# Finish of a Fourier layer: order of inverse row steps, channel steps and unit finishes on TensorE, and the PSUM banks that they use

## The chip, the cores and the metric

One Trainium2 chip, all eight cores; each core runs the same program on its own share of the batch. The metric is device time in microseconds, that of the slowest core. TensorE is called PE here, VectorE DVE, ScalarE ACT, GpSimd POOL and SyncE SP, as in the profile.

## The reference, cut to what matters

The part around the change is a Fourier neural operator (FNO) with four layers of width 32 on images of 64 × 64; what follows it (an attention block with an RWKV recurrence and a mixture of experts) is not touched. The input has 128 images, so a core has 16.

```python
x = coords @ fc0_w + fc0_b
x = jnp.transpose(x, (0, 3, 1, 2))
for sw, cw, cb in ((sw0, cw0, cb0), (sw1, cw1, cb1), (sw2, cw2, cb2), (sw3, cw3, cb3)):
    x1 = _spectral_conv(x, sw)                       # rfft2, 20 x 20 modes mixed over channels, irfft2
    x2 = jnp.einsum('bchw,oc->bohw', x, cw) + cb[None, :, None, None]
    x = _gelu(x1 + x2)
x = jnp.transpose(x, (0, 2, 3, 1))
x = _gelu(x @ fc1_w + fc1_b)
return (x @ fc2_w + fc2_b)[..., 0]
```

Everything is in 32-bit floats. The transforms are products with small DFT matrices.

## The kernel before, in words

The kernel is written by hand in engine programs: each engine has one list of instructions in a fixed order, and semaphores tie the lists together. No scheduler moves anything; what stands first in PE's list is issued first.

A layer `l` goes like this. PE takes the forward transform over W (the Y step, line 845, 32 steps) and over H (line 871), mixes the modes over channels (line 897), and the results go through DRAM to come back as V in eight groups, loaded by DMA (`v_first`, `v_loaded[g]`). Then comes the finish, which the change touches. It has three kinds of steps on PE:

- `back_over_h(n)`, n = 0 to 15 (line 913), the inverse transform over H of one sixteenth: two matmuls of 40 × 128 by 40 × 320 into a pair of PSUM banks, `z_pair(n)`. DVE then transposes the pair into `ZS` (`z_turn(n)`, line 1141) and counts it in `z_dve`. A row step may not write its pair before DVE has turned what stood there: it waits on `z_dve`.
- `channels(m)`, m = 0 to 7 (line 924): eight matmuls that start the results of units 2m and 2m+1 in their result banks with the 1 × 1 channel mixing of the layer's input. It counts in `c_ps`, and it waits on `x_ready`, which ACT raises by 2 with each unit's gelu, since a gelu frees the unit's pair of banks.
- `finish(n)`, n = 0 to 15 (line 938): 32 matmuls of 64 × 64 by 64 × 64 that add the inverse transform over W of unit n into its pair of result banks, `OUT_PAIRS[n % 3]`. It waits for `c_ps` and for turns: units 0, 2, 4, 6 need the first four turns of the layer, units 1, 3, 5, 7 the first eight, units 8, 10, 12, 14 twelve, and 9, 11, 13, 15 all sixteen. It counts in `o_ps`.

ACT applies the gelu with bias to each unit as `o_ps` comes (line 1046), in the order of the units, and writes the layer's output over its input. POOL and DVE take half sums of that (`half_sums`, line 265), DVE transposes them (line 1088), and these feed the next layer's Y step. The Y step writes into four single banks in a ring, `Y_RING`; behind the last layer `fc1` (line 983) writes pairs of banks, `FC1_PAIRS`.

A matmul in 32-bit floats goes through the array in two passes, and the trace shows each pass as a row with a weight load of its own: a row step is 4 rows of the trace, a channel step 16, a unit finish 64.

PSUM has eight banks. Before, three pairs of result banks, 0/1, 2/3 and 4/5, go round over the units; the row steps alternate between pairs 6/7 and 4/5 for n under 8 and use only pair 6/7 after that, since pair 4/5 then holds results. So from n = 9 on a row step waits for the turn of the one just before it.

The order of PE's steps is written out at line 954: channel step 0; row steps 0 to 7; then for each n from 0 to 15 finish n, row step 8 + n while there is one, and after each odd n the next channel step.

## Time and profile before

| | |
|---|---|
| median of 3 runs | 600.35 us (597.35 to 603.05) |
| the profiled execution's own time | 598.21 us |
| its span, on the slowest core (7) | 596.2 us |
| spans of the eight cores | 586.4 to 596.2 us |
| granted TensorE clock, mean of a core | 0.907 to 0.930 |
| PE busy | 510.7 us, 86% of the span, 9965 matmul rows |
| DVE, ACT, POOL busy | 48%, 37%, 34% |

The rows further down are of the slowest core. A row of the timeline gives the start, the length, the engine, the line, the operation with its operands, and how many instructions of one kind in a row it stands for; in brackets stand the idle time ahead of it on its engine and what ended that. "issue" means that the engine waited for nothing that the profile shows. Matmuls are pipelined, so a row's length runs a little into the next one's start. A row of the groups by line gives the busy time of all such instructions over the whole span, their mean, and the idle time ahead of them by what ended it.

### The profile page before, as it was taken

The page shows a single profiled execution, that of the slowest core. Times are in us where ns is not written, and L with a number is a line of the kernel's source. Part 1 is how long each engine was busy: PE and PEld are TensorE (multiplying, and loading weights), DVE is VectorE, ACT ScalarE, POOL GpSimd, SP SyncE. Part 2 cuts the span into 40 slices and gives each one's busy share as a digit, 9 for nine tenths or more (in the row PEclk, how much of TensorE's full clock was granted, in tenths as well). Part 3 has the DMA queues.
Part 4 walks back from the last instruction along what each step waited for, and adds up shares of the span by engine and source line. Part 5 has one row for each costly group of instructions (what it writes and reads, how often), then busy time and mean ns, then how long its engine had stood idle before and what let it go on. Part 6 is the DMA issues. An engine that isn't in the chain of part 4 may idle for free.

```text
span 596.2 us, 21386 instructions; the slowest of 8 cores (586.4 to 596.2 us)
## 1 busy us (share of the span) xinstructions
PE 510.7 (86%) x9965; PEld 337.8 (57%) x9965; DVE 287.7 (48%) x417; ACT 223.4 (37%) x326; POOL 201.5 (34%) x117
## 2 busy tenths in 40 slices
PE   7399997978899698889979988997997899986993
PEld 2388872535689454569935556993554422243562
DVE  0364377425466563645754464585540000277567
ACT  2034532324571013358001436700233577652442
POOL 1600420636935144874506397450000000233011
PEclk9599998679999879999975999996799899987997
DMA  5110014100001221000131100003300000000000
GB/s 118 27 51 2 3 25 143 55 5 3 9 3 25 71 87 47 3 9 3 25 97 60 47 3 8 4 24 110 134 4 3 2 1 0 1 0 0 1 1 18
DMA packets 8656, 18.42 MB, mean 31 GB/s; under 512 B 2232, under 2 KB 4408, under 8 KB 8440
## 3 DMA queue, kind: packets, MB, share of 16 engines
q1 hardware_dynamic: 6800, 16.10, 9.0%
q8 instruction: 78, 1.28, 0.9%
q10 hardware_dynamic: 1704, 0.96, 0.8%
q14 instruction: 10, 0.08, 0.0%
q0 software_dynamic: 64, 0.00, 0.0%
HBM read 10.24 MB, written 0.26 MB: 18 GB/s over the span
## 4 chain that ended last, share of the span: by engine, by line
PE 65%; DVE 20%; issue 7%; DMA 5%; ACT 3%; SPq 0%; ACTq 0%; DVEq 0%
PE ps L938 10%; PE ps L924 10%; PE ps L913 9%; PE ps L845 9%; PE ps L871 9%; PE ps L983 5%; DMA modes<-fc_b 3%; PE ps L969 3%; DVE modes L1131 3%; DVE modes L1141 2%; DVE arena L1073 2%; ACT arena L1046 2%; DMA arena<-modes 2%; DVE arena L1088 2%; DVE arena L1141 2%
## 5 line engine op out<-in xcount | busy, mean ns | idle before, releaser
L1046 ACT ACTIVATE arena<-ps,arena 128x1024 f32<-128x1024 f32 x64 | 70.3, 1114 | 188.8 <-PE ps L938 188.8
L280 POOL TENSOR_TENSOR arena<-arena 128x1024 f32<-128x1024 f32 (+1 forms) x52 | 83.3, 1634 | 165.0 <-DMA arena<-sw 89.0
L265 POOL TENSOR_TENSOR modes<-arena 128x1024 f32<-128x1024 f32 x42 | 98.3, 2377 | 52.4 <-ACT arena L1046 40.6
L1023 ACT ACTIVATE modes<-ps 128x320 f32<-128x320 f32 x128 | 61.1, 483 | 38.5 <-PE ps L845 30.9
L845 PE MATMUL ps<-arena 128*64 128x80 f32 x2048 | 72.9, 233 | 2.6 <-DVE arena L1088 2.0
L845 PEld LDWEIGHTS ps<-arena 128*64 128x64 f32 x2048 | 71.6, 138 | 4.1 <-DVE arena L1088 2.5
L1141 DVE STREAM_TRANSPOSE arena<-ps 128x1024 f32<-128x1024 f32 x32 | 40.0, 1250 | 69.0 <-PE ps L913 69.0
L924 PE MATMUL ps<-arena 64*64 64x512 f32 x512 | 67.0, 632 | 7.1 <-ACT arena L1046 4.7
L1088 DVE STREAM_TRANSPOSE arena<-modes 128x1024 f32<-128x1024 f32 x48 | 56.1, 1217 | 15.7 <-PE ps L938 8.0
L913 PE MATMUL ps<-arena 40*128 40x320 f32 x160 | 49.5, 741 | 13.8 <-DMA arena<-modes 9.2
L938 PEld LDWEIGHTS ps<-arena,modes 64*64 64x64 f32 x2048 | 40.6, 154 | 32.3 <-issue 21.1
L871 PEld LDWEIGHTS ps<-arena,modes 128*64 128x64 f32 x1280 | 53.6, 137 | 3.0 <-DVE arena L1116 2.3
L871 PE MATMUL ps<-arena,modes 128*64 128x80 f32 x1280 | 54.7, 233 | 0.0
L938 PE MATMUL ps<-arena,modes 64*64 64x64 f32 x2048 | 45.6, 244 | 8.1 <-issue 5.9
L1141 DVE STREAM_TRANSPOSE modes<-ps 128x1024 f32<-128x1024 f32 x32 | 38.8, 1238 | 26.1 <-PE ps L913 25.9
L938 PEld LDWEIGHTS ps<-arena 64*64 64x64 f32 x2048 | 33.9, 135 | 27.7 <-issue 23.4
L938 PE MATMUL ps<-arena 64*64 64x64 f32 x2048 | 36.4, 222 | 13.3 <-issue 10.2
L1116 DVE COPY arena<-ps 128x320 f32<-128x320 f32 (+1 forms) x48 | 22.7, 482 | 46.0 <-PE ps L871 46.0
L512 POOL TENSOR_TENSOR parts<-arena 128x512 fp32r<-128x512 f32 x2 | 2.5, 1263 | 116.7 <-DVE modes L1148 116.7
L913 PEld LDWEIGHTS ps<-arena 40*128 40x128 f32 x160 | 19.7, 284 | 37.9 <-issue 24.5
L924 PEld LDWEIGHTS ps<-arena 64*64 64x64 f32 x512 | 17.6, 138 | 37.6 <-issue 26.3
L1053 ACT ACTIVATE arena<-ps,arena 128x1024 f32<-128x1024 f32 x32 | 34.0, 1112 | 12.2 <-PE ps L983 12.1
(138 smaller groups left out, 516.9 us busy)
## 6 DMA issues: line engine op xcount, KB each, us to landing
arena<-sw SPq DMA_DIRECT2D x8, 640.0 KB, 5.3
arena<-modes SPq DMA_DIRECT2D x24, 100.0 KB
modes<-modes SPq DMA_DIRECT2D x24, 100.0 KB
arena<-tail_w SPq DMA_DIRECT2D x1, 1804.5 KB, 8.8
arena<-sw SPq DMA_DIRECT2D x4, 320.0 KB, 4.0
modes<-x SPq DMA_DIRECT2D x4, 256.0 KB
arena<-modes SPq DMA_DIRECT2D x16, 50.0 KB
arena<-modes ACTq DMA_DIRECT2D x8, 100.0 KB
```

The lines of the kernel that those rows point to most:

```text
L265: ops.tensor_tensor(halves[e % 6].rearrange("p (h w) -> p h w", w=32), src[:, 0], src[:, 1], ALU.subtract if odd else ALU.add).then_inc(do ...
L280: nc.gpsimd.tensor_tensor(dst, src.to_broadcast([128, 8, Q, CH]), own.to_broadcast([128, 8, Q, CH]), ALU.mult).then_inc(w_spread, 1)
L845: m = mm(o[p:p + 64, :, odd], T[u % 2][:, c0 + p // 64:c0 + 128:2], over_w[:, 80 * odd:80 * odd + 80], start=True, stop=True)
L871: m = mm(bank(F2_RING[n % 4])[p:p + 64, 2 * KR * c:2 * KR * c + 2 * KR], Y[:, c0:c0 + 64], over_h[:, 2 * KR * ri:2 * KR * ri + 2 * KR], st ...
L913: m = mm(o, back_h[rows, :], V[g][rows, VW // 2 * oh:VW // 2 * oh + VW // 2], start=True, stop=True)
L924: ins = mm(bank8(OUT_PAIRS[(2 * m + i) % 3] + g)[cols], cw[rows, rows], xcols(2 * m + g, i)[rows], start=True, stop=False)
L938: m = mm(bank(OUT_PAIRS[n % 3] + g)[cols, 64 * h:64 * h + 64], ZS[o][q, z0:z0 + 127:2], back_w[q, q], start=False, stop=h == 7)
L1023: nc.scalar.activation(dst[:, :, :, 2 * u:2 * u + 2], src, ACT.Identity).then_inc(y_sb, 1)
L1046: nc.scalar.activation(dst, src, ACT.Gelu, bias=cb).then_inc(x_ready, 2)
L1053: nc.scalar.activation(gel[v % 4], pair, ACT.Gelu, bias=fc1_b).then_inc(g_sb, 1)
L1088: nc.vector.transpose(dst, src).then_inc(t_sb, 1)
L1141: nc.vector.transpose(dst, src).then_inc(z_dve, 1)
```

## The change

Three things are written otherwise.

PE's order in the finish: channel step 0 and six row steps (before: eight), finish 0, row steps 6 and 7, finish 1; then for n = 1 to 4 a round of two row steps, channel step n and finishes 2n and 2n+1; then for n = 5 to 7 channel step n and two finishes.

The banks: result pairs are now listed per unit. Units 0 to 9 take turns on pairs 0/1 and 2/3, units 10 to 15 use 4/5, 6/7, 0/1, 2/3, 4/5, 6/7; the row steps alternate between pairs 4/5 and 6/7 throughout. `Y_RING` and `FC1_PAIRS` are turned to match.

The waits: a row step waits for the turn of the row step two before it, always. Channel steps 1 to 4 wait for all gelus up to unit 2m−1 (before: 2m−2); channel steps 5 to 7 for those up to unit 2m−3. Y's first step waits for the gelu of unit 14 and its third for that of unit 15 (before: the third alone, for unit 14); `fc1`'s first three steps wait for later gelus than before.

The instructions of DVE, ACT, POOL and SP keep their order, and the number of PE's stays.

```diff
-        Y_RING, F2_RING, S_RING, Z_PAIRS = (6, 7, 4, 5), (0, 1, 2, 3), (4, 5, 6, 7), (6, 4)
-        OUT_PAIRS = (0, 2, 4)
+        Y_RING, F2_RING, S_RING, Z_PAIRS = (4, 5, 6, 7), (0, 1, 2, 3), (4, 5, 6, 7), (4, 6)
+        OUT_PAIRS = (0, 2) * 5 + (4, 6, 0, 2, 4, 6)
...
-        FC1_PAIRS, FC2_BANK = (6, 2, 4), 0
+        FC1_PAIRS, FC2_BANK = (2, 4, 6), 0
...
         def z_pair(n):
-            return Z_PAIRS[n % 2 if n < 8 else 0]
+            return Z_PAIRS[n % 2]
...
-                        if l and n == 2:
-                            pe.wait_ge(x_ready, l * 32 + 22)
+                        if l and n in (0, 2):
+                            pe.wait_ge(x_ready, l * 32 + 22 + n)
...
                     if n >= 2:
-                        pe.wait_ge(z_dve, l * 16 + (n - 1 if n <= 8 else n))
+                        pe.wait_ge(z_dve, l * 16 + n - 1)
...
                 def channels(m):
-                    if m:
-                        pe.wait_ge(x_ready, l * 32 + 24 + 4 * m - 2)
+                    if m in (1, 2, 3, 4):
+                        pe.wait_ge(x_ready, l * 32 + 24 + 4 * m)
+                    elif m:
+                        pe.wait_ge(x_ready, l * 32 + 24 + 4 * m - 4)
...
-                for n in range(8):
+                for n in range(6):
                     back_over_h(n)
-                for n in range(16):
-                    finish(n)
-                    if n < 8:
-                        back_over_h(8 + n)
-                    if n % 2 and n < 15:
-                        channels(n // 2 + 1)
+                finish(0)
+                back_over_h(6)
+                back_over_h(7)
+                finish(1)
+                for n in range(1, 8):
+                    if n < 5:
+                        back_over_h(6 + 2 * n)
+                        back_over_h(7 + 2 * n)
+                    channels(n)
+                    finish(2 * n)
+                    finish(2 * n + 1)
...
-                pe.wait_ge(x_ready, (144, 148, 150, 152)[v])
+                pe.wait_ge(x_ready, (148, 150, 152, 152)[v])
...
-                    b = OUT_PAIRS[n % 3]
+                    b = OUT_PAIRS[n]
```

How the start of a layer's finish stands on PE, from row step 6 to channel step 1, before (L913 is a row step, two matmuls; L938 a unit finish; L924 a channel step; the names in brackets are the semaphores that a step waits on):

```order
L913 MATMUL ps<-arena 128x16x20 [waits z_dve,v_loaded3]
L913 MATMUL ps<-arena 128x16x20
L913 MATMUL ps<-arena 128x16x20 [waits z_dve,v_loaded3]
L913 MATMUL ps<-arena 128x16x20
L938 MATMUL ps<-arena,modes 64x64 [waits c_ps,z_dve]
L938 MATMUL ps<-arena,modes 64x64 x31
L913 MATMUL ps<-arena 128x16x20 [waits z_dve,v_loaded4]
L913 MATMUL ps<-arena 128x16x20
L938 MATMUL ps<-arena,modes 64x64 [waits c_ps,z_dve]
L938 MATMUL ps<-arena,modes 64x64 x31
L913 MATMUL ps<-arena 128x16x20 [waits z_dve,v_loaded4]
L913 MATMUL ps<-arena 128x16x20
```

The same place on PE after the change, from finish 0 on (the unit finish is now line 940):

```order
L940 MATMUL ps<-arena,modes 64x64 [waits c_ps,z_dve]
L940 MATMUL ps<-arena,modes 64x64 x31
L913 MATMUL ps<-arena 128x16x20 [waits z_dve,v_loaded3]
L913 MATMUL ps<-arena 128x16x20
L913 MATMUL ps<-arena 128x16x20 [waits z_dve,v_loaded3]
L913 MATMUL ps<-arena 128x16x20
L940 MATMUL ps<-arena,modes 64x64 [waits c_ps,z_dve]
L940 MATMUL ps<-arena,modes 64x64 x31
L913 MATMUL ps<-arena 128x16x20 [waits z_dve,v_loaded4]
L913 MATMUL ps<-arena 128x16x20
L913 MATMUL ps<-arena 128x16x20 [waits z_dve,v_loaded4]
L913 MATMUL ps<-arena 128x16x20
```

Finish 0 has moved ahead of row steps 6 and 7, and finish 1, which needs the turns of all eight, now comes directly behind row step 7, where finish 0 and row step 8 stood between; channel step 1 follows in both.

A round on PE before, from channel step 1 on:

```order
L924 MATMUL ps<-arena 64x512 [waits x_ready]
L924 MATMUL ps<-arena 64x512 x7
L938 MATMUL ps<-arena,modes 64x64 [waits c_ps,z_dve]
L938 MATMUL ps<-arena,modes 64x64 x31
L913 MATMUL ps<-modes,arena 128x16x20 [waits z_dve,v_loaded5]
L913 MATMUL ps<-modes,arena 128x16x20
L938 MATMUL ps<-arena,modes 64x64 [waits c_ps,z_dve]
L938 MATMUL ps<-arena,modes 64x64 x31
L913 MATMUL ps<-modes,arena 128x16x20 [waits z_dve,v_loaded5]
L913 MATMUL ps<-modes,arena 128x16x20
```

The same round on PE after (the channel step is now line 926):

```order
L926 MATMUL ps<-arena 64x512 [waits x_ready]
L926 MATMUL ps<-arena 64x512 x7
L940 MATMUL ps<-arena,modes 64x64 [waits c_ps,z_dve]
L940 MATMUL ps<-arena,modes 64x64 x31
L940 MATMUL ps<-arena,modes 64x64 [waits c_ps,z_dve]
L940 MATMUL ps<-arena,modes 64x64 x31
L913 MATMUL ps<-modes,arena 128x16x20 [waits z_dve,v_loaded5]
L913 MATMUL ps<-modes,arena 128x16x20
L913 MATMUL ps<-modes,arena 128x16x20 [waits z_dve,v_loaded5]
L913 MATMUL ps<-modes,arena 128x16x20
```

The two finishes of the round have come together, and so have its two row steps.

## Rows read from the trace of the kernel before

**Rows 1.** Groups of PE by line and form: busy, mean ns, idle before, releasers.

```profile
L924 PE MATMUL ps<-arena 64*64 64x512 f32 x512 | 67.0, 632 | 7.1 <-ACT arena L1046 4.7 <-ACT arena L1011 1.6 <-issue 0.8
L913 PE MATMUL ps<-arena 40*128 40x320 f32 x160 | 49.5, 741 | 13.8 <-DMA arena<-modes 9.2 <-DVE modes L1141 4.0 <-DVE arena L1141 0.3
L938 PE MATMUL ps<-arena,modes 64*64 64x64 f32 x2048 | 45.6, 244 | 8.1 <-issue 5.9 <-PE ps L924 2.2
L938 PE MATMUL ps<-arena 64*64 64x64 f32 x2048 | 36.4, 222 | 13.3 <-issue 10.2 <-PE ps L924 3.1
...
L913 PE MATMUL ps<-modes,arena 40*128 40x320 f32 x96 | 20.0, 493 | 2.3 <-DVE arena L1141 2.3
```

**Rows 2.** Timeline of PE, second layer, rounds from finish 3 on.

```profile
225.45 0.58 PE L938 MATMUL ps<-arena,modes 64*64 64x64 f32 x20 [0.56 <-issue]
...
230.69 0.57 PE L938 MATMUL ps<-arena,modes 64*64 64x64 f32 x18
232.35 0.94 PE L938 MATMUL ps<-arena,modes 64*64 64x64 f32 x46 [1.10 <-issue]
...
233.97 1.95 PE L924 MATMUL ps<-arena 64*64 64x512 f32 x16
236.09 1.19 PE L938 MATMUL ps<-arena,modes 64*64 64x64 f32 x64 [0.18 <-PE ps L924]
237.21 0.81 PE L913 MATMUL ps<-modes,arena 40*128 40x320 f32 x4
...
239.47 0.81 PE L913 MATMUL ps<-modes,arena 40*128 40x320 f32 x4 [0.32 <-DVE arena L1141]
240.21 1.95 PE L924 MATMUL ps<-arena 64*64 64x512 f32 x16
242.33 2.15 PE L938 MATMUL ps<-arena 64*64 64x64 f32 x128 [0.18 <-PE ps L924]
244.81 1.95 PE L924 MATMUL ps<-arena 64*64 64x512 f32 x16 [0.33 <-ACT arena L1046]
```

**Rows 3.** Timeline of PE, second layer, the end of the second half.

```profile
255.66 1.94 PE L924 MATMUL ps<-arena 64*64 64x512 f32 x15 [0.78 <-issue]
257.77 1.91 PE L938 MATMUL ps<-arena 64*64 64x64 f32 x112 [0.17 <-PE ps L924]
261.32 0.47 PE L938 MATMUL ps<-arena 64*64 64x64 f32 x16 [1.64 <-issue]
```

**Rows 4.** DMA queues of the page: packets, MB, share of 16 engines.

```profile
q8 instruction: 78, 1.28, 0.9%
```

**Rows 5.** Timeline of PE, second layer, row step 6 to channel step 1.

```profile
212.63 2.57 PE L913 MATMUL ps<-arena 40*128 40x320 f32 x8 [0.30 <-DVE modes L1141]
215.14 1.91 PE L938 MATMUL ps<-arena,modes 64*64 64x64 f32 x64
216.97 0.81 PE L913 MATMUL ps<-arena 40*128 40x320 f32 x4
...
219.23 0.81 PE L913 MATMUL ps<-arena 40*128 40x320 f32 x4 [0.33 <-DVE arena L1141]
219.97 1.95 PE L924 MATMUL ps<-arena 64*64 64x512 f32 x16
```

**Rows 6.** Timeline of PE, first layer, the gap in finish 3 and channel step 2.

```profile
121.70 0.69 PE L938 MATMUL ps<-arena,modes 64*64 64x64 f32 x11 [2.43 <-issue]
...
123.69 3.69 PE L924 MATMUL ps<-arena 64*64 64x512 f32 x16
```

**Rows 7.** Timeline of DVE, turns of the third layer's Y step.

```profile
266.42 9.13 DVE L1088 STREAM_TRANSPOSE arena<-modes 128x1024 f32<-128x1024 f32 x8 [0.36 <-PE ps L845]
```

**Rows 8.** Window: length, busy (x) of PE, PEld, DVE, ACT, POOL, granted clock, DMA.

```profile
214.00:216.00 2.00, 2.00 (x38) 1.14 (x40) 1.89 (x2) 0.00 (x0) 0.00 (x0) 0.50 0.29 113
```

**Rows 9.** Timeline of PE, third layer, row step 9 and channel step 1.

```profile
321.18 1.44 PE L913 MATMUL ps<-arena 40*128 40x320 f32 x4
322.55 3.66 PE L924 MATMUL ps<-arena 64*64 64x512 f32 x16
```

More of the change, by code:

```diff
@@ L923, in channels @@
                                 rows, cols = (slice(64 * b, 64 * b + 64) for b in (a, a ^ i))
-                                ins = mm(bank8(OUT_PAIRS[(2 * m + i) % 3] + g)[cols], cw[rows, rows],
+                                ins = mm(bank8(OUT_PAIRS[2 * m + i] + g)[cols], cw[rows, rows],
                                          xcols(2 * m + g, i)[rows], start=True, stop=False)
@@ L937, in finish @@
                                 q, cols = slice(64 * g, 64 * g + 64), slice(64 * a, 64 * a + 64)
-                                m = mm(bank(OUT_PAIRS[n % 3] + g)[cols, 64 * h:64 * h + 64],
+                                m = mm(bank(OUT_PAIRS[n] + g)[cols, 64 * h:64 * h + 64],
                                        ZS[o][q, z0:z0 + 127:2], back_w[q, q], start=False, stop=h == 7)
```

## The prediction, made before the changed kernel was run

> **What bounds it now.** I read the page first, then the groups of TensorE (PE) by line with what ended the idle time before each, then PE in order of time through the finish of the second layer, then the same stretch of the other layers and the granted clock. PE carries the span, and what the change touches is PE's finish: 16 inverse row steps over H (`back_over_h`, "row steps" b0 to b15), 8 channel steps (c0 to c7) and 16 unit finishes (f0 to f15) in each of four layers. VectorE (DVE) and ScalarE (ACT) wait for PE there and not the other way round, except in three small places. In the groups [rows 1] the reader is to see what PE waited for, over all four layers together: a row step for the DVE turn just before it, 2.3 us (second-buffer form) and 0.3 us; a channel step for ACT's gelu, 4.7 us; a row step for the first turns, 4.0 us. That is all that more banks and another order can take away. Beside it stand 5.9 and 10.2 us ahead of finishes put down to "issue", where PE waited for nothing that the profile shows.
>
> These gaps are regular. From 225.45 to 232.35 us in the second layer PE ran 20 rows of f3, 4 of b11, 16 of c2, 64 of f4, 4 of b12 and 18 of f5 (the first and the last of them are in [rows 2]): 126 rows. From 255.66 to 261.32 it ran 15 and 112: 127 [rows 3]. The profile's instruction queue moved 78 packets, 1.28 MB [rows 4], 16.4 KB each; over twice the 9965 matmuls (each has its weight load) 1.28 MB is 64 B an instruction, so a packet is 256 of them, about 127 rows and a few waits. I take the gap as PE waiting for its next block of instructions. Its size hangs on what ran in the block before: a channel step and 112 rows of finishes left 1.64 us [rows 3]; a channel step, f2, a row step and 44 rows of f3 left 0.56; with the row step only 18 rows ahead of the end it was 1.10 [rows 2].
>
> **The change part by part.** The number of instructions stays; they move.
>
> *Start of the finish.* Before, b0 to b7 run, then f0, b8, f1, b9, c1. Now b0 to b5, f0, b6, b7, f1, b8, b9, c1. f1 waits for the turns of all eight row steps. Before, f0 and b8 stand between b7 and f1 and cover the turn of b7; now nothing does. What a turn costs from the end of its row step to the first instruction that waits for it, one row pair shows: b8 ends at 217.78 (216.97 and 0.81), and b9, which waited for b8's turn, starts at 219.23 [rows 5]: 1.45 us of PE idle. Against it go the waits of b6 (0.30) and b9 (0.33) [rows 5]: net 0.82. With times: b5 ends at 212.33 (212.63 less 0.30); f0 at the low clock 1.91, b6 and b7 at 1.37 each, to 216.96; idle to 218.41; f1 1.12, two row steps 0.74 each: c1 at 221.01 instead of 219.97, 1.0 later. I take 1.0 in each layer: **+4.0**. Bounds: 0, if the clock is back one unit earlier because f0 stands 2.8 us earlier, and +6, if f1 and both row steps still run at the low clock.
>
> *Three rounds from c1 to c4.* A round without a gap took 6.24 us (233.97 to 240.21): channel step 2.12, finish 1.12, row step 0.74, finish with the wait behind it 1.52, row step 0.74 [rows 2]. Now: channel step 2.12, two finishes 2.15 (242.33 [rows 2]), two row steps 1.4 to 1.48: 5.7, so 0.54 less, twelve times: −6.5. Each channel step now waits for the gelu of the finish that ends two row steps before it; in the second half a gelu comes free one finish (half of 2.15) and 0.33, 1.40 us behind its own, so the two row steps just cover it: 0 to 0.1 us a round. The block gaps do not go. Counted from c0, the boundary that fell 44 rows into f3 falls 48 rows into f3 (c0 and c1 32 rows, b0 to b9 40, f0 to f2 192): right behind f2, with no row step between. A channel step and 112 rows of finishes is just what stood ahead of the 1.64 us one [rows 3], so the first gap of a layer becomes like it; the next has a channel step and two row steps ahead, 0 to 0.4. Four layers: 2.6 (the first, where the gap before is 2.43 [rows 6]) + 3 × 1.65 + 4 × 0.2 = 8.3 against 5.9 now: +2.4. The term: **−4.1**.
>
> *Second half, c5 to c7 and f8 to f15.* Four pairs of banks take away the wait for the gelu, 0.33 us three times a layer [rows 2] (twelve make 4.0 of the 4.7 us [rows 1]). Where the wait stands in the block that ends in a gap, PE only reaches the gap sooner: half is lost. **−2.1**; bounds 0 and −4.0.
>
> *Next layer and fc1.* Y's banks now begin with those of unit 14, so Y's first step waits for its gelu, one finish (1.12) before the end, where 1.40 are wanted: 0.28 us. It counts where the next turns wait for PE [rows 7] and not for DVE's own half sums; I take two such places: **+0.6**, bounds 0 and +1.1 (three layers and fc1).
>
> *Clock.* In each layer PE is granted 0.50 (1.2 GHz) from the wait for V's data until f0, f1 or c1; in the second layer it is still 0.50 at f0's start [rows 8] and back at b8, which took 0.81 [rows 5]. At the low clock a row step takes 1.37 instead of 0.74, a channel step 3.66 instead of 1.95 [rows 2, 9]. In the third layer c1 ran slow throughout [rows 9]. In the first the clock fell again behind the 2.43 us gap, and c2 took 3.69 [rows 6]. The change puts 1.45 us of idle just where it comes back, and gaps of 1.6 us where 0.6 and 1.1 stood. A return put off from f0 to the end of c1 costs 0.8 + 2 × 0.63 + 1.7 = 3.7; a new fall, from a row step through a channel step, 0.63 + 1.7 + 0.4 = 2.8. I take about one such event more over four layers: **+4**, bounds −2 and +13.
>
> The Trainium skill, "TensorE: Matmul & The Clock Gate", section "A second HAM failure mode: psum-queue depth-cycling", says that where a kernel cycles through banks, short idles of PE between groups of matmuls can make the clock go up and down, and that throughput goes by that and not by the time of one matmul. It speaks against the new idle before f1. The first layer's fall behind a gap agrees; whether 1.45 us do it no run here shows. By the rule in full the second rival would be the forecast.
>
> Sum: 4.0 − 4.1 − 2.1 + 0.6 = −1.6 at a fixed clock, +4 for the clock: +2.4 us. The profiled execution took 598.21 (span 596.2 and 2.0 around it), so 600.6; it lies 2.1 under the median of the runs, 600.35. For the median: 602.8, which I round to 603.
>
> **Rivals.** *Faster:* the gaps stay as they are, all 4.0 us of gelu waits go, and the earlier f0 brings the clock back before the third layer's c1 (1.7). 4.0 − 6.5 − 4.0 + 0.6 − 1.7 = −7.6: 592.7. For it: every wait that the change aims at is real [rows 1]. Against: a gap follows the rows before it, and those become quicker.
>
> *Slower:* the idle before f1 holds the clock at 0.50 through c1 in two layers, and the 1.65 us gap in f3 brings it down in two. −1.6 + 2 × 3.7 + 2 × 2.8 = +11.4: 611.8. It decides from the point at which the clock is not back when c1 begins. For it: the third layer now, and the fall in the first. Against: the second layer's clock rose within f0 while short waits stood all about it.
>
> *No change that shows:* the second half's saving is not passed on, since turns for the next layer are led by half sums on POOL and DVE that start from gelus, and no clock event comes: −1.6 + 2.1 = +0.5, 600.9.
>
> **How the numbers follow.** Forecast (599 to 606 of its own) 0.42, slower rival 0.28, no change 0.16, faster rival 0.14. About 1% (594.3 and 606.4) is what a measurement of this kernel can tell from no change. Faster by more than that: most of the faster rival, 0.12. Slower: the slower rival and the upper edge of the forecast, 0.32. Within: 0.56. The range from 594 to 611.5 leaves out most of the first and the top of the second.
>
> **What would show it.** In the profile after: idle of about 1.45 us before f1, put down to DVE's turn; two row steps together at 1.4 us with no wait for a turn; a gap of about 1.65 us some 48 rows into f3; no wait for ACT before c5 to c7; c1 starting about 1 us later behind b0. The forecast is wrong if the gap in f3 is under 1 us, if the idle before f1 is under 0.5, or if the clock in the finish comes back in other places than now in more than one layer.

## The result and the profile after

The changed kernel took 593.95 us in the median (591.97 to 598.29, 17 runs) beside 599.47 us for the kernel before, run beside it (median of 17): a ratio of 0.9909, 95% interval 0.9885 to 0.9932. Two later sets of runs, each with its own runs of before, gave 0.9916 (0.9880 to 0.9951) and 0.9894 (0.9862 to 0.9926). So the change makes the kernel about 0.9% faster, 5.5 us, where 0.4% slower was forecast.

The profiled execution (593.95 us, span 591.2 on core 3, cores 585.4 to 591.2, granted clock 0.901 to 0.907) answers to the rows of before like this. The groups of PE by line and form, with mean ns of one and the idle time ahead by what ended it:

```profile
L926 PE MATMUL ps<-arena 64*64 64x512 f32 x512 | 70.0, 647 | 5.5 <-issue 1.8 <-ACT arena L1018 1.6 <-ACT arena L1053 1.5
...
L913 PE MATMUL ps<-arena 40*128 40x320 f32 x160 | 46.2, 711 | 13.7 <-DMA arena<-modes 9.2 <-DVE modes L1148 4.4
L940 PE MATMUL ps<-arena,modes 64*64 64x64 f32 x2048 | 42.5, 246 | 10.7 <-DVE modes L1148 5.7 <-issue 2.8 <-PE ps L926 2.2
L940 PE MATMUL ps<-arena 64*64 64x64 f32 x2048 | 36.4, 222 | 13.9 <-issue 10.8 <-PE ps L926 3.1
...
L913 PE MATMUL ps<-modes,arena 40*128 40x320 f32 x96 | 17.3, 482 | 0.0
```

Beside [rows 1]: the wait of a row step for the turn just before it is gone (2.3 to 0.0), the channel steps' wait for gelus fell from 4.7 to 1.5, a new wait of 5.7 us for turns stands ahead of finishes, four times 1.42, and the "issue" idle ahead of finishes of the first half fell from 5.9 to 2.8, where I had put it up. That of the second half stayed (10.2, now 10.8).

The timeline of PE in the second layer, from row step 4 to the third round:

```profile
206.80 2.57 PE L913 MATMUL ps<-arena 40*128 40x320 f32 x8 [0.30 <-DVE modes L1148]
209.30 1.99 PE L940 MATMUL ps<-arena,modes 64*64 64x64 f32 x64
211.21 2.50 PE L913 MATMUL ps<-arena 40*128 40x320 f32 x8
215.13 1.98 PE L940 MATMUL ps<-arena,modes 64*64 64x64 f32 x64 [1.42 <-DVE modes L1148]
217.05 2.50 PE L913 MATMUL ps<-arena 40*128 40x320 f32 x8
219.48 3.54 PE L926 MATMUL ps<-arena 64*64 64x512 f32 x16
223.21 2.15 PE L940 MATMUL ps<-arena,modes 64*64 64x64 f32 x128 [0.19 <-PE ps L926]
225.30 1.35 PE L913 MATMUL ps<-modes,arena 40*128 40x320 f32 x8
226.70 1.95 PE L926 MATMUL ps<-arena 64*64 64x512 f32 x16
228.82 2.15 PE L940 MATMUL ps<-arena,modes 64*64 64x64 f32 x128 [0.18 <-PE ps L926]
...
232.30 1.95 PE L926 MATMUL ps<-arena 64*64 64x512 f32 x16
```

The idle before f1 is the predicted one, 1.42 us. A round takes 5.60 us (226.70 to 232.30) where 5.7 was worked out and 6.24 stood before [rows 2]. But f2 and f3 ran as one, with no gap in f3, and c1 took 3.54 us: the clock was still low. The windows of the same stretch say so (length, busy of PE, PEld, DVE, ACT and POOL, granted clock, DMA share, GB/s):

```profile
209.00:211.00 2.00, 2.00 (x66) 1.70 (x64) 1.66 (x2) 0.00 (x0) 0.00 (x0) 0.50 0.78 213
213.00:215.00 2.00, 0.72 (x4) 0.00 (x0) 2.00 (x2) 0.00 (x0) 0.95 (x1) 0.50 0.03 10
221.00:223.00 2.00, 2.00 (x12) 0.25 (x4) 0.00 (x0) 0.00 (x0) 2.00 (x2) 0.56 0.00 0
223.00:225.00 2.00, 1.81 (x121) 1.82 (x121) 0.00 (x0) 0.48 (x1) 0.34 (x1) 1.00 0.35 31
```

In the kernel before, the clock was back at b8 in this layer [rows 5]; now it is 0.50 through f0, the idle and f1, and comes back near the end of c1. Over eight cores and four layers, c1 ran at full clock (under 2.12 us) 17 times out of 32 in the profile of before and 6, 5 and 4 times in the three profiles of the changed kernel. The last gap of the layer is what it was [rows 3]:

```profile
254.18 1.91 PE L940 MATMUL ps<-arena 64*64 64x64 f32 x112 [0.17 <-PE ps L926]
257.73 0.47 PE L940 MATMUL ps<-arena 64*64 64x64 f32 x16 [1.64 <-issue]
```

In the first layer of this core the forecast gap in f3 does stand, at the row that was counted (f2 and 58 rows of f3 are 122), and the clock fell behind it, as before [rows 6]:

```profile
116.11 2.10 PE L940 MATMUL ps<-arena,modes 64*64 64x64 f32 x122 [0.18 <-PE ps L926]
121.05 0.48 PE L940 MATMUL ps<-arena,modes 64*64 64x64 f32 x6 [2.83 <-issue]
...
123.89 3.55 PE L926 MATMUL ps<-arena 64*64 64x512 f32 x16
```

One core can mislead here, so the stages are added up over all eight. A stage runs from the first row of b0 to that of c1, from there to c4, from there to the end of f15, and from there to the next layer's b0 (or the end of the span). In us, summed over the four layers, mean of eight cores; "mean c1" is the time from the first to the last row of channel step 1, over 32 of them (where its waits are split, up to 0.6 us of wait is in it); the last column has the idle times over 0.25 us inside f0 to f7, us a core, and how many there were on eight cores:

| kernel (one profile each) | b0 to c1 | c1 to c4 | c4 to end of f15 | f15 to next b0 | mean c1 | gaps in f0 to f7 |
|---|---|---|---|---|---|---|
| before | 67.4 | 82.0 | 86.1 | 258.3 | 2.63 | 4.35 (38) |
| changed | 71.5 | 75.2 | 84.1 | 260.8 | 3.19 | 1.41 (7) |
| changed, second set | 70.7 | 74.1 | 84.4 | 260.6 | 3.25 | 0.68 (3) |
| changed, third set | 71.0 | 74.1 | 84.3 | 260.4 | 3.31 | 0.71 (4) |
| second finish alone | 67.6 | 80.5 | 82.8 | 261.7 | 2.51 | 3.90 (35) |
| first finish alone | 71.0 | 73.3 | 86.2 | 258.5 | 3.05 | 0.82 (4) |
| changed, old start | 66.3 | 75.1 | 85.5 | 259.1 | 2.92 | 3.50 (18) |
| changed, b8 ahead of f1 | 68.2 | 73.1 | 84.8 | 260.7 | 3.31 | 0.50 (2) |
| the same, third set | 68.5 | 72.7 | 86.6 | 259.5 | 3.12 | 0.66 (3) |
| changed, half sums | 72.0 | 74.4 | 83.8 | 259.7 | 3.22 | 1.13 (6) |
| second finish and half sums | 67.2 | 80.8 | 83.4 | 257.6 | 2.58 | 4.40 (37) |
| b8 ahead and half sums | 68.9 | 73.0 | 86.1 | 259.1 | 3.34 | 0.21 (1) |
| changed, blocks moved | 70.9 | 81.8 | 71.7 | 268.7 | 3.33 | 4.67 (24) |
| changed, PE kept busy | 69.5 | 74.8 | 84.5 | 266.1 | 3.22 | 0.74 (3) |

The kernels of the later rows are those of the experiments below. The means of the three profiles of the changed kernel less before are +3.7, −7.5, −1.8 and +2.3, together −3.3 us on a mean core.

### The profile page after: what moved, and what is told of

Its sections match the earlier page's. It is cut to its first block, busy times and chain, and to the rows that moved or that the text cites. A ratio compares the mean times of both kernels' runs of the same rounds, so it can differ in the third digit from the quotient of the medians.

```text
span 591.2 us, 21386 instructions; the slowest of 8 cores (585.4 to 591.2 us)
## 1 busy us (share of the span) xinstructions
PE 504.7 (85%) x9965; PEld 338.6 (57%) x9965; DVE 286.2 (48%) x417; ACT 222.0 (38%) x326; POOL 201.6 (34%) x117
## 4 chain that ended last, share of the span: by engine, by line
PE 62%; DVE 20%; issue 7%; DMA 5%; ACT 5%; SPq 0%; ACTq 0%; DVEq 0%
PE ps L940 11%; PE ps L926 11%; PE ps L871 9%; PE ps L845 9%; PE ps L913 6%; PE ps L990 5%; ACT arena L1053 5%; DVE modes L1148 4%; DMA modes<-fc_b 3%; PE ps L976 3%; DVE modes L1138 3%; DVE arena L1080 2%; DMA arena<-modes 2%; DVE arena L1095 2%; PE ps L809 1%
## 5 line engine op out<-in xcount | busy, mean ns | idle before, releaser
L1053 ACT ACTIVATE arena<-ps,arena 128x1024 f32<-128x1024 f32 x64 | 69.1, 1113 | 186.8 <-PE ps L940 186.8
L926 PE MATMUL ps<-arena 64*64 64x512 f32 x512 | 70.0, 647 | 5.5 <-issue 1.8
L1148 DVE STREAM_TRANSPOSE arena<-ps 128x1024 f32<-128x1024 f32 x32 | 38.1, 1229 | 64.2 <-PE ps L913 64.2
L913 PE MATMUL ps<-arena 40*128 40x320 f32 x160 | 46.2, 711 | 13.7 <-DMA arena<-modes 9.2
L940 PE MATMUL ps<-arena,modes 64*64 64x64 f32 x2048 | 42.5, 246 | 10.7 <-DVE modes L1148 5.7
L940 PE MATMUL ps<-arena 64*64 64x64 f32 x2048 | 36.4, 222 | 13.9 <-issue 10.8
L1123 DVE COPY arena<-ps 128x320 f32<-128x320 f32 (+1 forms) x48 | 22.7, 482 | 46.0 <-PE ps L871 46.0
L926 PEld LDWEIGHTS ps<-arena 64*64 64x64 f32 x512 | 18.7, 142 | 37.8 <-issue 27.3
L913 PEld LDWEIGHTS ps<-arena 40*128 40x128 f32 x160 | 20.3, 281 | 33.1 <-issue 19.4
L1060 ACT ACTIVATE arena<-ps,arena 128x1024 f32<-128x1024 f32 x32 | 33.8, 1112 | 10.8 <-PE ps L990 10.8
```

What stands on the lines that cost most here:

```text
L913: m = mm(o, back_h[rows, :], V[g][rows, VW // 2 * oh:VW // 2 * oh + VW // 2], start=True, stop=True)
L926: ins = mm(bank8(OUT_PAIRS[2 * m + i] + g)[cols], cw[rows, rows], xcols(2 * m + g, i)[rows], start=True, stop=False)
L940: m = mm(bank(OUT_PAIRS[n] + g)[cols, 64 * h:64 * h + 64], ZS[o][q, z0:z0 + 127:2], back_w[q, q], start=False, stop=h == 7)
L1053: nc.scalar.activation(dst, src, ACT.Gelu, bias=cb).then_inc(x_ready, 2)
L1060: nc.scalar.activation(gel[v % 4], pair, ACT.Gelu, bias=fc1_b).then_inc(g_sb, 1)
L1148: nc.vector.transpose(dst, src).then_inc(z_dve, 1)
```

## The experiments

They were timed in three sets, each beside its own runs of the kernel before, and a ratio is to those. The first (before: 596.79 us in the median) has the second finish alone, the first finish alone, the old start and row step 8 ahead of f1; the changed kernel itself is not in it. The second (before: 599.48) has the changed kernel, the half sums, the moved blocks and PE kept busy; the third (before: 600.29, on another chip) has row step 8 ahead again, alone and with the half sums, the second finish with the half sums, and the changed kernel. The kernel before alone differs by 3.5 us between sets, so kernels of different sets are compared with care. Three things were open: where the gain came from, why the gap in f3 had gone, and why the stretch behind f15 had become longer.

**The second finish alone.** The order and the banks of the first finish stay as before.

```diff
-        OUT_PAIRS = (0, 2, 4)
+        OUT_PAIRS = (0, 2, 4, 0, 2, 4, 0, 2, 4, 0, 6, 2, 4, 0, 6, 2)
...
-                        pe.wait_ge(x_ready, l * 32 + 24 + 4 * m - 2)
+                        pe.wait_ge(x_ready, l * 32 + 24 + 4 * m - (2 if m < 5 else 4))
...
```

(The difference is to the kernel before. Y's ring and first waits and fc1's pairs and waits follow the new pairs.)

> The kernel before with four pairs of result banks for units 8 to 15 alone; the first finish, its order and its row-step banks stay as before. Theory A (the second half's saving is handed back in the next layer's Y step, because the half sums there are led by POOL's chain that starts at gelu 7): the three waits of 0.33 us for a gelu in c5 to c7 go, c4 to the end of f15 gets about 0.5 us shorter per layer, the stretch from there to the next b0 about 0.6 longer, and the time is within 1.5 us of before. Theory B (most of the gain of the change is the second half's): 3 to 5 us less than before.

Measured: 0.9996 (0.9968 to 1.0024), no gain. c4 to the end of f15 became 3.3 us shorter and the stretch behind it 3.4 longer. Theory A holds, and its place can be seen. DVE takes two half sums when gelu 15 is through; on the slowest core of this kernel, second layer, in DVE's timeline:

```profile
258.63 4.97 DVE L265 TENSOR_TENSOR modes<-arena 128x1024 f32<-128x1024 f32 x2 [5.32 <-ACT arena L1046]
```

and in POOL's timeline of the same core:

```profile
237.96 23.42 POOL L265 TENSOR_TENSOR modes<-arena 128x1024 f32<-128x1024 f32 x10 [8.17 <-ACT arena L1046]
```

POOL's ten half sums run from gelu 7 to 261.4 us, into those of DVE, which take 4.97 us for two. In the first profile of the changed kernel, core 3, the same place reads

```profile
259.55 4.03 DVE L265 TENSOR_TENSOR modes<-arena 128x1024 f32<-128x1024 f32 x2 [6.21 <-ACT arena L1053]
263.50 9.12 DVE L1095 STREAM_TRANSPOSE arena<-modes 128x1024 f32<-128x1024 f32 x8
```

where in before the eight turns waited 0.36 us for PE [rows 7] they now follow the half sums with no wait: DVE leads. The sooner gelu 15 comes, the longer the two lie beside POOL's, and POOL's run does not start from gelu 15 but from gelu 7.

**The first finish alone.** The changed kernel, with three pairs in the second half.

```diff
-        OUT_PAIRS = (0, 2) * 5 + (4, 6, 0, 2, 4, 6)
+        OUT_PAIRS = (0, 2) * 5 + (4, 0, 2, 4, 0, 2)
...
-                        pe.wait_ge(x_ready, l * 32 + 24 + 4 * m - 4)
+                        pe.wait_ge(x_ready, l * 32 + 24 + 4 * m - 2)
...
```

(Y's waits and fc1's pairs and waits follow.)

> The changed kernel with three pairs of result banks in the second half, so that c5 to c7 wait for gelus as before; the first finish in rounds as changed. Theory A (the gain is that of the three rounds c1 to c4, less the later start): b0 to c1 about 1 us longer per layer than before, c1 to c4 about 1.7 us shorter, 3 to 5 us less in all. Theory B (the gain is the second half's): within 1.5 us of before.

Measured: 0.9965 (0.9944 to 0.9987), 2.4 us between the medians (594.40 and 596.79), under the 3 to 5 expected, while the stages of a mean core moved as theory A had it or more (+3.6, −8.6, +0.1, +0.2). On a mean core that is −4.7 us, where the changed kernel has −3.3: there the gain of the change is that of the three rounds, and the second finish brings none by itself. How much of the 5.5 us on the slowest core is the first finish's stays open, since the changed kernel was not timed in this set and before ran 2.7 us faster in it.

**The old start.** The changed kernel with b0 to b7, f0, b8, f1, b9 ahead of c1, and c1 to c4 waiting for their second gelu only ahead of their second half.

```diff
-                for n in range(6):
-                    back_over_h(n)
-                finish(0)
-                back_over_h(6)
-                back_over_h(7)
-                finish(1)
+                for n in range(8):
+                    back_over_h(n)
+                finish(0)
+                back_over_h(8)
+                finish(1)
+                back_over_h(9)
                 for n in range(1, 8):
-                    if n < 5:
+                    if 1 < n < 5:
...
```

> The changed kernel with the old start (b0 to b7, f0, b8, f1, b9, then c1 and the rounds); each of the channel steps c1 to c4 waits for its second gelu only ahead of its second half. Theory A (the 1.42 us of idle before f1 and the clock that comes back later cost 4 us in b0 to c1): b0 to c1 back to about 16.8 us a layer, 1 us less than in the changed kernel; and as c1 then runs at full clock in some layers, a gap of about 1.6 us for the next block of instructions comes back in f3 there; net 1 to 3 us less than the changed kernel, 6 to 9 less than before. Rival (the start is hidden: what it loses is made up by faster steps behind it, whatever the clock): within 1 us of the changed kernel, 4 to 6 less than before.

Measured: 0.9934 (0.9905 to 0.9962). b0 to c1 came to 66.3 us, as expected and 4.7 under the changed kernel. And the gaps came back: 18 of them, 3.50 us a core, where the changed kernel has 3 to 7 and 0.7 to 1.4. Twelve of them stand in f3, and how quick c1 is does not decide it: f3 has a gap in 8 of the 18 places where c1 with its wait took up to 2.6 us, and in 4 of the 14 where it took longer. What does is told with the packets below. The ratio is no better than the changed kernel's 0.9894 to 0.9916, so the "1 to 3 us less" was missed on the slowest core. On a mean core the gain is there: the four stages add up to 486.0 us, where the three profiles of the changed kernel have 489.8 to 491.6. The distance from the mean core to the slowest took it back: 5.7 us over these runs, 3.4 to 4.3 over the changed kernel's.

**Row step 8 ahead of f1.** b8 stands in the idle before f1.

```diff
                 back_over_h(7)
+                back_over_h(8)
                 finish(1)
+                back_over_h(9)
                 for n in range(1, 8):
-                    if n < 5:
+                    if 1 < n < 5:
...
```

(The waits of c1 to c4 are split as in the old start.)

> The changed kernel with row step 8 moved ahead of f1 (b0 to b5, f0, b6, b7, b8, f1, b9, c1), channel steps c1 to c4 with their waits split as in the kernel with the old start. Theory A: the 1.42 us before f1 shrink to under 0.3, about 0.4 us of wait for the turn of b6 comes ahead of b8, c1 starts 0.8 to 1 us earlier behind b0 than in the changed kernel; 2 to 3 us less than the changed kernel, if no gap comes back in f3. Rival (the idle only moves from f1 to b8): 1.2 us of wait ahead of b8, no difference to the changed kernel.

> The changed kernel with row step 8 ahead of f1, again, now beside the changed kernel on one chip. If the idle of 1.42 us before f1 and what follows it in the clock are worth anything at the end, 2 to 4 us less than the changed kernel; if the slowest core takes it back, within 1 us.

Measured: 0.9906 (0.9873 to 0.9938) in the first set and 0.9864 (0.9818 to 0.9909) in the third, where the changed kernel beside it had 0.9894. That is 0.3%, 1.8 us, a little under the 2 to 4 expected, and the intervals overlap. PE's timeline of the slowest core in the third set, second layer:

```profile
205.96 1.98 PE L940 MATMUL ps<-arena,modes 64*64 64x64 f32 x64
207.87 1.35 PE L913 MATMUL ps<-arena 40*128 40x320 f32 x8
210.12 0.81 PE L913 MATMUL ps<-arena 40*128 40x320 f32 x4 [0.91 <-DVE modes L1150]
211.16 1.98 PE L940 MATMUL ps<-arena,modes 64*64 64x64 f32 x64 [0.23 <-DVE modes L1150]
213.07 1.44 PE L913 MATMUL ps<-arena 40*128 40x320 f32 x4
214.44 3.70 PE L926 MATMUL ps<-arena 64*64 64x512 f32 x16
```

Here 0.91 us of wait moved to b8 and 0.23 stayed at f1: of 1.42 only 0.28 went, much as the rival had it; b6 and b7 ran quick on this core (1.35 us for both), so PE came to b8 early and waited for DVE's turn there. On a mean core b0 to c1 became 2.5 us shorter (71.0 and 68.5 in the third set). The clock was low through c1 again (3.70), and the gaps stayed away (2 and 3 of them).

**Half sums in another order.** POOL takes those that need gelu 3 alone first, and has eight instead of ten behind gelu 7.

```diff
-        FOLDS = [(u, hh) for u in range(2) for hh in range(2)] + [(u, hh) for hh in range(2) for u in (2, 3)]
-        TURNS = (0, 1, 2, 3, 4, 6, 5, 7)
+        FOLDS = [(u, hh) for hh in range(2) for u in range(2)] + [(u, hh) for hh in range(2) for u in (2, 3)]
+        TURNS = (0, 2, 1, 3, 4, 6, 5, 7)
```

> The changed kernel; POOL takes its half sums for the next layer in another order: the two of slot pair (1, 0), which need gelu 3 alone, come ahead of the two of (0, 1), which need gelu 7, so that POOL does not idle between them. Theory A (the second half's saving is handed back, since POOL's run of ten half sums from gelu 7, 23.4 us, still goes on when DVE takes its two behind gelu 15 and both slow each other down): POOL's run behind gelu 7 is eight long, some 18.7 us, and ends ahead of gelu 15; DVE's two half sums take about 2.9 us instead of 4.0 to 5.0; the next layer starts about 1 us earlier each time; 2 to 4 us less than the changed kernel. Rival (the turns wait for PE's own Y step anyway): no change beyond 1 us.

> The kernel before with four pairs of result banks for units 8 to 15 alone, which gained nothing, and POOL's half sums in the new order. Theory A (its 3.2 us in the second half were handed back because POOL's ten half sums went on behind gelu 15): DVE's two half sums take 2.4 us instead of 4 to 5.5, f15 to the next b0 falls back to the length before or under it, and 2 to 4 us of the second half's saving now reach the end. Rival (the saving is lost elsewhere, in gaps or in the clock): still within 1 us of before.

Measured on the changed kernel: 0.9900 (0.9868 to 0.9932) beside 0.9916 for the changed kernel in the same set, so the 2 to 4 us expected did not come. The mechanism did: DVE's two half sums took 2.36 us in all 24 places (eight cores, three layers), and the three stretches from f15 to the next layer's b0 came to 131.9 us together, what they take in before (131.9) and less than in the changed kernel (133.1 to 133.8). Other stages took it back (the start 1.3 us longer, the stretch behind the last layer 1.0 longer than in the second set's profile of the changed kernel), which no run explains.

On the second finish alone: 0.9931 (0.9899 to 0.9963) instead of 0.9996 in the first set, and f15 to the next b0 fell from 261.7 to 257.6 us. So these half sums were what handed the second finish's saving back in that place. That the whole 0.7% is that saving is not shown: the new order was not run on the kernel before by itself, where DVE's two half sums also lie beside POOL's (2.42 to 4.53 us), so a part may be the order's own. DVE's timeline of that kernel, slowest core:

```profile
255.87 2.36 DVE L265 TENSOR_TENSOR modes<-arena 128x1024 f32<-128x1024 f32 x2 [9.08 <-ACT arena L1046]
```

and POOL's:

```profile
234.10 18.77 POOL L265 TENSOR_TENSOR modes<-arena 128x1024 f32<-128x1024 f32 x8 [3.11 <-ACT arena L1046]
```

POOL ends at 252.9, ahead of gelu 15, and DVE's two take 2.36 us instead of 4.97.

**Moving the blocks of instructions.** 32 small matmuls more at the start of PE's list.

```diff
             for n in range(WARM_FIRST):
                 mm(bank(1), idle[:, 0:128], idle, start=True, stop=True)
+            for n in range(32):
+                mm(bank(1)[:, 0:64], idle[:, 0:128], idle[:, 0:64], start=True, stop=True)
```

> The changed kernel with 32 small matmuls (64 rows of the trace, a quarter kilobyte each) more at the very start, where PE waits for the input. If the gaps put down to issue are PE waiting for a block of 256 instructions, each of them moves 64 rows ahead: f15 at 48 rows in the second layer becomes f14 at 48 rows, f3 at 58 rows in the first layer becomes f2 at 58 rows, and there it shrinks to under 0.5 us, since c1 and two row steps stand in the block before it. If they come from the place in the program (banks, the last unit), they stay in f15 and f3. Time within 2 us of the changed kernel either way.

Measured: 0.9941 (0.9903 to 0.9978), 1.6 us over the changed kernel beside it. No gap of the old places is left on any core. In the second layer, slowest core:

```profile
229.62 2.14 PE L942 MATMUL ps<-arena,modes 64*64 64x64 f32 x125 [0.18 <-PE ps L928]
233.48 0.33 PE L942 MATMUL ps<-arena,modes 64*64 64x64 f32 x3 [1.73 <-issue]
...
249.37 2.15 PE L942 MATMUL ps<-arena 64*64 64x64 f32 x128 [0.18 <-PE ps L928]
```

f15 runs through, and the gap stands in f7, 61 rows in. Counted in PE's matmul rows from the program's start it opens at row 4393, three times 127 behind the row of the changed kernel's f3 boundary (4012): on the same grid. The place in the program does not make the gaps. The expectation missed which points of the grid keep a gap: f14 at 48 rows is one, and has none; c7 ends 48 rows ahead of it and not 112. The stages say one thing more. With most of the gaps of its second half gone, the finish from c4 on is 12 us shorter than the changed kernel's, and the stretch behind it 8 us longer: most of what is saved there is lost again before the next layer's b0.

**Keeping PE busy through the wait for V.**

```diff
                 channels(0)
+                if l:
+                    pe.wait_ge(s_sb, l * 15 + 15)
+                    for n in range(6):
+                        mm(bank(7), idle[:, 0:128], idle, start=True, stop=True)
```

> The changed kernel with six dummy matmuls (128 x 128 by 128 x 512) into a free bank behind c0 in layers 1 to 3, where PE waits 3.3 us for V's data. Theory A (the low clock from there to the end of c1 costs time, f0, f1 and c1 at 1.9, 1.9 and 3.7 us instead of 1.1, 1.1 and 2.1): the clock falls later or comes back earlier in those layers, b0 to c1 is 1 to 2 us shorter, c1 runs at 2.1 us in part of the cores; 2 to 5 us less than the changed kernel, part of it lost again to a gap in f3. Rival (what decides is the row steps that wait for turns, not the wait for V): the clock falls as before, no change, or 0.5 us more a layer where V comes before the dummies end.

Measured: 1.0004 (0.9976 to 1.0031), and it tells less than hoped, as the dummies were too long. PE's timeline, second layer:

```profile
198.69 5.42 PE L960 MATMUL ps<-arena 128*128 128x512 f32 x12
```

5.42 us where 3.3 were to be filled, so each b0 came about 2 us late. On the clock it does answer. The windows of the same core:

```profile
206.00:208.00 2.00, 1.28 (x8) 0.66 (x8) 2.00 (x3) 0.00 (x0) 0.00 (x0) 1.00 0.46 156
208.00:210.00 2.00, 1.68 (x10) 0.60 (x8) 1.69 (x3) 0.00 (x0) 0.00 (x0) 0.72 0.62 161
...
222.00:224.00 2.00, 2.00 (x16) 0.49 (x8) 0.78 (x1) 0.00 (x0) 1.14 (x1) 0.50 0.00 0
```

The clock was full to the first row steps, fell all the same while these waited for turns, and was low through c1. Filling the wait for V is not enough to keep it.

**Both edits together, and the changed kernel beside it.**

> The changed kernel with both edits: row step 8 ahead of f1 (waits of c1 to c4 split), and POOL's half sums in the new order. If they act in different places (b0 to c1, and f15 to the next b0), their savings add: 2 to 4 us for the first and 1 to 2 for the second, so 3 to 6 us less than the changed kernel of the same call, 8 to 11 less than before. If the clock or a gap for instructions takes one of them back, no more than the better of the two.

> The changed kernel as it is, beside the other kernels of this call, as their point of comparison: 0.989 to 0.993 of before.

> The changed kernel as it is, on the chip of the other runs, as the point of comparison for them. 0.989 to 0.993 of before, if the gain does not hang on the chip; the two kernels that change its start (old start, row step 8 ahead of f1) should then lie 0 to 3 us under it.

Measured: row step 8 ahead of f1 with the new half sums 0.9827 (0.9795 to 0.9858), median 590.12 us; the changed kernel in the same set 0.9894 (0.9862 to 0.9926), 594.12 us. This is the version that beats both, by 10 us on before and 4 on the changed kernel, with intervals that do not meet. That the savings add is not shown: the moved row step by itself made 1.8 of the 4 us in the same set, its interval (0.9818 to 0.9909) overlaps that of both edits, and on a mean core the stages add up to 487.1 us with the half sums and 487.3 without.

## Why the prediction was wrong, step by step

- **Start, +4.0: the size right, by two misses that offset each other.** +3.4 to +4.2 measured. The idle before f1 is 1.42 us for 1.45 worked out (1.53 on a mean core, 6.1 in four layers). But the waits that went were 1.2 us and not 2.5, since a mean core has less of them than the slowest, so PE's idle time from b0 to c1 grew by 4.9 (5.8 to 10.7). Its busy time fell by 1.2 (61.6 to 60.4), which was not in the sum.
- **Rounds, −4.1: too small by 3.4, by the gap.** The round itself was right: 5.60 us in the row above, and with gaps and the slow part of c1 taken off (74.5 − 0.93 − 4 × 1.30) ÷ 12 = 5.70 over all, as worked out. The step that failed is "the first gap of a layer becomes like it" (the 1.64 us one), +2.4 in the sum. The boundary fell where it was counted (48 rows into f3 in the second layer; the old-start kernel, with more waits, has its gap there at 49), but the gaps went: 4.35 us a core became 0.7 to 1.4, which is −3.4, so this term alone is off by 5.8 us. The sum took the size of a gap from the rows that stand ahead of it, as if a block of instructions were always asked for at the same place. The packets below show that it is not: before, the block for the boundary in f3 came late in 22 of 32 places; in the changed kernel it came early in every layer but the first. What is left of the term: −6.5 for the rounds, −3.4 for the gaps (4.35 to a mean of 0.93), and + 4 × (3.25 − 2.63) = +2.5 for slower channel steps make −7.4; −7.5 was measured. (The 5.9 us of gaps that the sum began from are the slowest core's; a mean core has 4.35.)
- **Clock, +4 on top: the right sign, too large by 1.5.** The slower rival's mechanism came true: c1 at full clock 4 to 6 times in 32 instead of 17, mean granted clock of the runs 0.906 instead of 0.919. Its price did not: the slow c1 is the +2.5 above, and up to c1 little was left to lose, since f0 and f1 took 1.98 and 1.87 us on a mean core before already, and 1.98 and 1.92 after. One reading was wrong beside it: the clock is not at 0.50 from the wait for V in each layer, since in the first layer of before the row steps b0 and b1 still ran in 1.35 us together. The page of the Trainium skill that the prediction weighed, "TensorE: Matmul & The Clock Gate", section "A second HAM failure mode: psum-queue depth-cycling", is borne out in so far as the mean clock fell, but throughput did not go by it here: the kernel became faster at a lower clock. Whether it was the idle before f1 that held the clock down is not shown: with row step 8 ahead of f1 most of that idle only moved (0.91 us to b8), and c1 stayed slow.
- **Second half, −2.1: right in its place, −1.6 to −2.0, and lost behind it.** "Next layer, +0.6" is the second step that failed: +2.1 to +2.5, and not by Y's banks. Of it 1.3 to 1.9 stand in the three places where the next layer waits for half sums, and 0.4 to 0.8 behind the last layer, which no run explains. The third rival named the half sums, without their price: DVE's two become longer the sooner gelu 15 comes, 2.36 us alone and up to 5.9 beside POOL's. The kernels with the new half-sum order show it.
- **From one core to the slowest: left out.** The sum was made for one core, and the metric is the slowest of eight. In the second set the mean of the core spans fell from 591.4 (28 runs) to 587.7 us (10 runs), and the distance from it to the slowest from 5.8 to 3.9; in the third from 592.1 to 588.1 and from 5.5 to 3.4. So some 2 of the 5.5 us are a smaller spread in these two sets; it may be less, since before had 4.9 in the first set and the changed kernel 4.3 in the 17 runs of the result. That c1 to c4 became more alike (20.0 to 24.8, 18.7 to 22.4, 18.7 to 20.4 and 19.4 to 21.1 us over the cores before; in the second to fourth layer 17.9 to 19.0, 16.8 to 18.9 and 18.5 to 19.0 after, but 18.5 to 22.7 in the first) points to the gaps as its source; no run shows it by itself.

Together: gaps −5.8, clock −1.5, next layer +1.7, spread some −2, and 0.3 each way for the start and the second half: −7.6 of the 8.0 us between +2.4 and −5.6 (0.94%, the mean of the three sets).

The gap in f3 goes by when its block of instructions is asked for. The trace has the packets of the instruction queue, 16,384 bytes each. Worked out from them, around f3 and f5 of the second layer:

```
kernel    packet starts   lasts   gap ends   behind the packet's end
before        223.14      0.92     225.45      1.39
before        229.70      1.18     232.35      1.47
before        258.85      1.07     261.32      1.40
changed       217.71      1.43     no gap (f2 and f3 run on from 223.21)
changed       249.49      1.10     252.07      1.48
changed       255.26      1.12     257.73      1.35
```

Each of the eleven gaps put down to issue inside finishes and channel steps of the first two layers, on these two cores, ends 1.35 to 1.54 us behind a packet's end, so PE waits for that packet. In the changed kernel the one for f3, by its order, started 1.8 us ahead of c1; before it started 3.2 us behind c1's start (219.97).

Over all eight cores and four layers the start of that packet falls in two groups, and f3 goes by the group:

| kernel | packet starts late: 3.0 to 5.8 us behind c1's start | of these, gap in f3 | packet starts early: 2.7 us ahead of c1's start to 0.3 behind | of these, gap in f3 |
|---|---|---|---|---|
| before, 32 places | 22 (7, 6, 1 and 8 in the four layers) | 22 | 10 | 0 |
| changed, three profiles, 96 places | 13 (all in the first layer) | 13 | 83 | 0 |
| changed, old start, 32 places | 12 | 12 | 20 | 0 |

A slow c1 is not what took the gaps away. In the changed kernel c1 was slow in 10 of the 13 places with a gap, and at full clock in 12 of the 83 without one. Here are one of each: the first layer on core 4, where the packet started 4.6 us behind c1's start, and the third layer on core 7, where it started 1.6 us ahead of it.

```profile
114.06 3.41 PE L926 MATMUL ps<-arena 64*64 64x512 f32 x16
117.66 2.10 PE L940 MATMUL ps<-arena,modes 64*64 64x64 f32 x122 [0.19 <-PE ps L926]
121.44 0.34 PE L940 MATMUL ps<-arena,modes 64*64 64x64 f32 x6 [1.68 <-issue]
```

```profile
316.34 1.95 PE L926 MATMUL ps<-arena 64*64 64x512 f32 x16
318.47 2.15 PE L940 MATMUL ps<-arena,modes 64*64 64x64 f32 x128 [0.18 <-PE ps L926]
```

What stays open is what puts a packet early or late. A packet started 1.1 to 4.3 us behind the gap before it in the kernel before (232.35 to 233.43, 225.45 to 229.70). The changed kernel, with its new start, has 83 of 96 early where before has 10 of 32; the old start, whose steps up to c1 are those of before, has 20 of 32. So the order of the steps ahead of c1 seems to bear on it, and is not all; what decides no run here shows.

## What to carry to other kernels

Where an engine waits for its own instructions, do not price the wait from the steps that stand ahead of it alone: read from the trace when the packet of that block starts, over all cores and layers, since moving steps can move that start by several us. A saving at the end of a stage counts only if what starts from its last product does not slow down when it starts earlier; see which two engines will then run side by side. Where the metric is the slowest of many cores, ask of a change whether it makes the cores more alike.

## What the runs showed of the hardware that was not expected

- DVE's two half sums (128 x 1024, 32-bit) took 2.36 us where POOL was idle and up to 5.9 us where POOL ran its own; POOL's ten took 23.3 to 23.4 us, and 24.4 in some of the places where DVE's lay beside them longest. In before a half sum of DVE's that began beside POOL's run ended 1.08 us behind the end of that run in 24 of 24 places, whether it had begun 0.2 or 2.3 us ahead of that end; alone one takes 1.21 us. So it made hardly any way until POOL was through.
- PE's blocks of 256 instructions lie on a fixed grid in its list: 64 matmul rows more at the start moved every gap. The same grid point that cost 1.64 us with 112 rows of finishes behind a channel step cost nothing with 48.
- Whether PE idles at a point of the grid went by the start of the block's packet: a gap in f3 in 47 of 47 places where it started 3.0 us or more behind c1's start, and in none of 113 where it started by 0.3 us behind (before, changed and old start).
- In the kernel with dummies the clock was at 1.00 up to 208 us and then fell, while row steps waited 0.32 to 1.01 us for turns, and it was still 0.50 in c1.
